# Eight result buffers instead of four in the routed down-projection, and late weight pieces issued one per tile

### What is the reference?

```python
xn = _layernorm(x)
x = x + attn(xn) + ffn(xn)

# ffn
hard = one_hot(argmax(logits + router_bias), 2)
w = where(hard > 0.5, ste, 0)                 # one expert per token
g = silu(einsum('nd,edf->enf', flat, Wg))
u = einsum('nd,edf->enf', flat, Wu)
y = einsum('enf,efd->end', g * u, Wd)         # F = 2048, D = 1024
routed = einsum('ne,end->nd', w, y)
shared = silu(flat @ Sg) * (flat @ Su) @ Sd
```

### What does the change do?

Eight result buffers take the place of four, the new four lying in `e1`, and pieces 4 to 7 of the second half's weights are issued after tiles 1, 2, 3 and 4, one each, where all four were issued after tile 1. Nothing is computed differently.

```diff
-NZ, NY = 6, 4
+NZ, NY = 6, 8
...
-    yout = [part(e0, 2048 * i, [512], F32) for i in range(NY)]
+    yout = [part((e0, e1)[i // 4], 2048 * (i % 4), [512], F32) for i in range(NY)]
...
             store_y(j)
             if j + NZ < NJ:
                 fetch_z(j + NZ)
-            if j == last_tile(0):
-                for piece in range(4, 8):
-                    load_draw(1, piece)
+            if 1 <= j < 5:
+                load_draw(1, 3 + j)
```

### What does the profiler show before the change?

The page is one execution under the profiler, slowest core; times in us unless marked ns, Lnnn a source line. Parts: engine busy times, 40 slices in busy tenths (PEclk is TensorE's granted clock), DMA queues, the critical chain, the costliest instruction groups (busy, mean ns, idle before and its releaser), DMA issues.

```text
span 1060.3 us, 19358 instructions; the slowest of 8 cores (1050.0 to 1060.3 us)
## 1 busy us (share of the span) xinstructions
PE 1016.1 (96%) x6843; PEld 587.1 (55%) x6843; DVE 446.9 (42%) x859; ACT 408.1 (38%) x706; POOL 276.4 (26%) x292
## 2 busy tenths in 40 slices
PE   3999999899999999999999999999999999998994
PEld 1454454455554444444444544598999989843442
DVE  3756676578752122122111111355555555523431
ACT  4756666588841111111022110033233332644652
POOL 2133235554310000010143432112000000156661
PEclk9999999999999999999999999999999999999998
DMA  9692112233019842210243445236665534096441
GB/s 254 173 230 37 21 22 21 20 36 67 4 43 166 135 75 41 40 21 1 80 139 132 147 120 159 80 59 142 120 107 96 104 76 81 13 178 224 133 140 51
DMA packets 33964, 100.30 MB, mean 95 GB/s; under 512 B 7499, under 2 KB 7627, under 8 KB 31184
## 3 DMA queue, kind: packets, MB, share of 16 engines
q0 software_dynamic: 16384, 66.38, 31.9%
q1 hardware_dynamic: 17200, 32.15, 9.9%
q10 hardware_dynamic: 288, 0.52, 0.3%
HBM read 124.20 MB, written 21.53 MB: 137 GB/s over the span
## 4 chain that ended last, share of the span: by engine, by line
PE 88%; DMA 3%; ACT 2%; issue 2%; DVE 2%; another core or an unknown queue 1%; POOL 1%; ACTq 0%; SPq 0%; DVEq 0%; POOLq 0%
PE pb L588 11%; PE pb L578 11%; PE pb L511 10%; PE pb L547 10%; PE pb L357 10%; PE pb L522 9%; PE pb L610 6%; PE pb L544 5%; PE pb L363 3%; PE pb L331 2%; DMA out<-e,row 2%; PE pb L412 2%; DMA hT<-x 1%; PE pb L433 1%; PE pb L369 1%
## 5 line engine op out<-in xcount | busy, mean ns | idle before, releaser
L357 PE MATMUL pb<-xr,e 128*128 128x512 bf16 x512 | 130.6, 381 | 1.7 <-DVE e L705 1.7
L1097 ACT ACTIVATE hT<-pb 128x256 bf16<-128x256 f32 x135 | 50.2, 372 | 209.6 <-PE pb L578 209.6
L588 PE MATMUL pb<-xr,e 128*128 128x256 bf16 (+1 forms) x1008 | 127.8, 267 | 0.9 <-issue 0.9
L578 PE MATMUL pb<-xr,e 128*128 128x256 bf16 (+1 forms) x1008 | 127.7, 267 | 0.0
L511 PE MATMUL pb<-xr,gur 128*128 128x512 bf16 x512 | 119.8, 379 | 0.4 <-DVE e L740 0.4
L610 PE MATMUL pb<-xr,hT 128*128 128x512 bf16 x480 | 110.5, 383 | 5.6 <-ACT xr L1091 2.8
L547 PE MATMUL pb<-e,hT 128*128 128x512 bf16 x512 | 115.7, 379 | 0.0
L1146 POOL TENSOR_TENSOR misc<-misc 128x512 bf16<-128x512 bf16 x64 | 74.0, 1156 | 125.4 <-ACT misc L1044 122.6
L522 PE MATMUL pb<-xr,gur 128*128 128x512 bf16 x448 | 105.8, 379 | 0.0
L1065 ACT ACTIVATE hT<-pb 128x512 bf16<-128x512 f32 x64 | 38.1, 597 | 167.9 <-PE pb L511 167.9
L887 DVE TENSOR_TENSOR hT<-hT,pb 128x512 bf16<-128x512 bf16 x56 | 38.5, 687 | 151.2 <-PE pb L522 151.1
(11 more groups left out here) (168 smaller groups left out, 1280.6 us busy)
## 6 DMA issues: line engine op xcount, KB each, us to landing
e<-GUr POOLq DMA_DIRECT2D x16, 1024.0 KB, 9.9
gur<-GUs POOLq DMA_DIRECT2D x16, 512.0 KB, 7.6
misc<-x SPq DMA_DIRECT2D x32, 256.0 KB, 3.1
z<-misc SPq DMA_DIRECT2D x32, 256.0 KB, 2.0
hT<-x SPq DMA_DIRECT2D x10, 512.0 KB, 7.0
e<-Wqk POOLq DMA_DIRECT2D x8, 512.0 KB
e<-Ds POOLq DMA_DIRECT2D x2, 2048.0 KB, 21.9
e<-Dr POOLq DMA_DIRECT2D x8, 512.0 KB, 12.0
```

The lines of the kernel that those rows point to most:

```text
L357: mm = pe.matmul(bank[:], wqk[it % 2][:, 0 if kind == "q" else 1, i, :], xnT[:, i, 512 * n:512 * (n + 1)], start=(i == 0), stop=(i == 7))
L578: mm = pe.matmul(pb[GB[n % 4]][:, 0:width], wts[:, 0, td, :], xs(td, cols.start, cols.stop), start=(td == 0), stop=(td == 7))
L588: mm = pe.matmul(pb[UB[n % 4]][:, 0:width], wts[:, 1, td, :], xs(td, cols.start, cols.stop), start=(td == 0), stop=(td == 7))
```

### How long did it take before?

| what | value |
|---|---|
| time, median of 3 (range) | 1063.18 us (1061.8 to 1064.39) |
| profiled execution, its time | 1062.19 us |
| span of its slowest core (core 3) | 1060.3 us |
| spans of all cores | 1050.0 to 1060.3 us |
| TensorE busy | 1016.1 us (96% of the span) |
| VectorE, ScalarE, GpSimd busy | 446.9, 408.1, 276.4 us |
| routed down on core 3, first to last matmul | 922.16 to 1047.56 us |
| 16 matmuls of a tile, start to start | 3.45 us (932.14 to 935.60) |
| store of tile 0: issued, next use of its buffer | 927.40 us, 941.76 us |
| TensorE idle before L610 until VectorE's copy, L944, cores 0 to 7 | 0.8, 4.5, 1.2, 2.8, 1.5, 3.2, 0.8, 5.2 us |
| granted clock on core 3, 956:960, 960:962, 962:964, 964:966 | 0.97, 0.50, 0.72, 1.00 |
| share of the 16 DMA engines busy, 940:960 and 1000:1020 | 1.04, 0.46 |

### Faster or slower?

Change in run time: -0.95%.

The kernel after takes 1053.7 us (median of 16 runs; 1064.82 us before, measured beside it). The ratio is 0.9905, with a 95% interval of 0.9882 to 0.9927: about 10 us faster.

What follows compares the result with a forecast made beforehand. Routed down was taken as bound by TensorE, except where the second half's weights come in. 2.82 us of stall plus 1.68 us of slow matmuls (4.5 us) and 0.5 us gave 5.0 us, so 1058.2 us, between 1054.0 and 1061.8 us.

Steps and rivals of the forecast that it cites:

- The wait for the store: Routed down: VectorE sat 12.53 us before evacuating tile 6, until tile 2's store landed from behind eight weight pieces.
- The fetches of tiles 9 to 11: Routed down: each one piece (about 4 us of queue) deeper; evacuations may be about 10 us late at no cost.
- 4.5 us for the stall of 2.82 us and the matmuls at the lower clock: Profiled core, routed down: 2.82 us of TensorE stall and 1.68 us of slow matmuls both go.
- The later stall behind ScalarE's two copies: Routed down: of 2.32 us, about 0.4 us is structural, the rest may go or stay; 0.5 us of gain counted.
- the other slow cores: They stood 4.5 and 5.2 us behind the same copy, so should gain at least as much and not set the end.
- The strongest way to the other side: Fetches of tiles 9 to 12 block VectorE, TensorE stands 3 us once or twice, clock drops: about 1065.5 us; slower given 0.05.

Runs made afterwards that it cites:

- the buffers alone: Eight result buffers against the kernel before, pieces 4 to 7 still issued in one burst after tile 1: 1061.02 us, ratio 0.997; repeated, ratio 0.9972.
- the spacing alone: Kernel before, still four result buffers, with pieces 4 to 7 issued one per tile: 1062.45 and 1059.58 us; repeated, ratio 0.9979.
- without the late pieces: Kernel before with pieces 4 to 7 of the second half's weights neither loaded nor waited for, results wrong: 1056.6 us, ratio 0.9921.

### Why was the prediction right in direction and too small?

Two causes of about equal size make the measured gain, and only the first is explained to its end. The first is the wait that the prediction named: VectorE stood 10 to 15 us before the evacuation of tile 6, until the store of tile 2 had landed from behind eight weight pieces. Eight buffers with that wait kept took 1065.59 us, ratio 1.0001 to the kernel before; without it, either half of the change alone (eight buffers, or the pieces one per tile) brought the group of four cores that ended earlier from 1055.2 us to 1050.2 or 1049.9 us, and the full change to 1050.6 us. That is 4.6 us for the full change. On the slowest of all eight cores, which is what the metric takes, the same medians are 1061.6 us before, 1058.7 and 1058.4 us with either half, and 1051.7 us with the full change. So the wait that was taken away shows there as only 3 us as long as the second cause stays. That cause, the other part of the 10 us, is a second delay, mostly on the other four cores: TensorE's signal that a tile is done reaches ScalarE and VectorE several us late. The full change meets it less often, for a reason that was not found, and the prediction did not have it.

- **The wait for the store binds the stage, and the change takes it away: right.** After the change VectorE waits for no store, and routed down takes 119.1 us on core 3 where it took 125.5 us.
- **The fetches of tiles 9 to 11 may come late, inside a slack of about 10 us: right.** The fetch of tile 10 was waited for, 1.63 us on core 6, at no cost to TensorE. With the buffers alone VectorE waited 6.87 us for a fetch on core 0, with the pieces still in one burst, and TensorE ran on. With the spacing alone VectorE stood 16.7 us before evacuations on one core, in six waits of at most 3.9 us, and TensorE ran on as well. What costs is one wait beyond the slack, not the sum of the waits.
- **4.5 us for the stall of 2.82 us and the matmuls at the lower clock (5.08 us in place of 3.40 us): right as a size.** It agrees with the 4.6 us of the four cores that ended earlier, and on core 3 itself the 6.5 us that the stage lost are these 4.5 us and the 1.8 us of the next step, but for 0.2 us. The granted clock was 0.50 for a while after the stall on core 3. The Trainium skill, page "TensorE: Matmul & The Clock Gate", section "What's actually happening", says that an array which has idled is clocked at 1.2 GHz until it has been busy again; the trace agrees, with 0.50 of 2.4 GHz after the stall and 1.00 again once TensorE had run on.
- **The later stall behind ScalarE's two copies, counted as 0.5 us of 2.32 us, "the rest may go or stay": mis-sized.** 1.8 us of it went, and 0.51 us is what the copies cost by themselves, on all cores after the change. The rest was the second delay: on core 3 ScalarE's first copy began at 977.14 us, 5.05 us after the engine was free, where 3.23 us is the rule on the cores without the delay.
- **The step that failed: the other slow cores "should gain at least as much and not set the end. That gives 5.0 us".** The metric is the slowest of eight cores. Core 3, from which the sum was taken, had entered the stage 2.8 us later than core 1 (922.0 and 919.2 us) and so ended with it, though core 1 had lost more inside the stage: 128.1 us, 119.1 after, a gain of 9.1 us, against 6.5 us on core 3. In three series the slower group of four cores took 1061.2, 1061.4 and 1064.2 us before, and the quieter group about 1055 us; the sum priced the quieter group's loss. The full change brings both to about 1051 us.
- **The strongest way to the other side (late fetches that stop TensorE, 1065.5 us)** did not come. Seven runs of the full change took longer, up to 1065.5 us on the slowest core. One of them was profiled: its core 1 took 1061.7 us, ScalarE waited there 6.1 us with no named releaser, and VectorE waited for no fetch. That is the second delay. The other six have no profile.

What the second delay is, the traces show; what causes it is open. It is TensorE's "tile done" signal coming late. In the kernel before, on core 0, ScalarE had passed its wait for the weight pieces at 966.67 us, and from 973.67 to 977.08 us it stood at the wait for a tile of TensorE. On core 3 the late instruction waits for nothing else. The pieces are thus not what is late. Nor does TensorE pause: on core 3 the signals of two tiles in a row came 0.16 us apart, where the matmuls of one take 3.4 us. The same pair 0.16 us apart stands in profiles of either half alone and of the full change (its slow core 1, at 983.21 and 983.37 us).

Shown is further: in every profile that has it, it stands on one group of four cores of the chip, mostly between 968 and 985 us. Several cores of the group come out of it at nearly the same time after their own first instruction (976.9, 977.1 and 977.2 us before; 974.1, 974.5 and 974.6 us with the buffers alone); how the cores' starts lie to each other the profile does not tell. TensorE lost up to 7.2 us in one go to it. The groups of four ended more than 4 us apart in 44 of 57 runs of the kernel before, in 33 of 36 of either half, in 7 of 29 of the full change and in 3 of 8 without the late pieces. So how often it is met seems to depend on the late pieces and on what waits beside them, but no run shows by what link; without the late pieces it also stood at 1006 to 1038 us, long after any piece. It does not help to make the place it hits less tight: with one of ScalarE's two copies moved to VectorE and the buffers alone, the kernel still took 1059.45 us (median of the runs compared; the kernel before 1066.0 us on that chip), and ScalarE waited 9.97 us on one core. What holds the signal up, and which half of the change matters more for it, was not found.

### What carries over to other kernels?

Look for the one wait that goes beyond the slack of the buffers, and count what lies ahead of its transfer in the queue: a store that was issued behind eight pieces of 512 KB landed 20 us later, and either more buffers or fewer pieces ahead of it was enough. On a program of several cores, take the sum from the core that loses most in the stage and not only from the one that ends last, and look at the spans of all of them: a wait that no releaser explains, on four of eight cores only, was worth as much here as the wait that was understood. For such a wait, look in the chain at the wait instruction that ended last before it: its line says which signal was late, and that took the weight pieces off the list here. And where two edits each cure the same wait, measure each one beside the whole on the same chip, since half a per cent depends on the chip and on the run.

### What did the runs show of the hardware that had not been expected?

- A group of four cores can end 8 to 9 us after the other with no cause that the profile names. With the buffers alone cores 0 to 3 of one chip took 1050.0 us and cores 4 to 7 took 1059.2 us, and on another chip it was the other way round (1058.5 and 1050.5 us).
- After a stall of 4.9 us (buffers alone, core 7) the next 15 matmuls took 5.08 us in place of 3.40 us, so a stall of that length costs a third more than it shows.
- VectorE took waits for transfers of 16.7 us in all, in pieces of at most 3.9 us, without any loss, with four banks between it and TensorE.
- TensorE's signal that a tile is done can come several us after the work: on core 3 of the kernel before that of tile 14 came at 982.95 us and that of tile 15 at 983.11 us, with 3.4 us of matmuls between them. On core 1 of the kernel with the moved copy the two lay 0.18 us apart, and TensorE then stood 7.2 us.
